# A graph layer with layernorm: the order of edge chunks and node blocks is turned to start at block 25, and the cap on runnable units goes

## The chip, the cores and the metric

The kernel runs on one core of a Trainium2 chip. The metric is the device time of one execution in microseconds (us). A second number is used here too: the span of one profiled execution, from its first to its last instruction.

## What is computed

There are N = 100000 nodes with 64 features and E = 50000 edges with 32 features. `dst` is sorted and drawn as 100000 times the square of a uniform number, so low nodes receive many more edges than high ones. Cut to what matters:

```python
msg = concatenate([x[src], edge_attr], axis=1) @ W1 + b1          # (50000, 128)
agg = segment_sum(msg, dst, num_segments=100000)                  # (100000, 128)
y   = x + concatenate([x, agg], axis=1) @ W2 + b2                 # (100000, 64)
out = (y - mean(y)) / sqrt(var(y) + 1e-5)                         # over the 64 features
```

## The kernel before

**Edges.** The 50000 edges are cut into 391 chunks of 128 and one empty one. Four chunks make a batch, two batches make a round (k = 0 to 48). GpSimd (POOL) issues 8 indirect DMAs a round, one a chunk, which gather the rows of x at `src` into `feat` (L381). `feat` holds two rounds for each half h, so the gather of round k waits for `feat_used`, that is for TensorE's transposes of round k-2 (L378). TensorE (PE) transposes a round (`turn`, L409), ScalarE (ACT) copies the result to SBUF (`keep_feat`, L556), and TensorE multiplies it by the combined weights (`message`, L417). The 512 columns of one round's z (8 chunks by 64) are then split into three bf16 parts: ACT takes the high part (`z_highs`, L578), DVE the rest (`z_rests`, L725), ACT the middle part (`z_mids`, L584), and DVE the low part (`z_lows`, L792). `ps_z` and `z_rest` are single buffers. All parts stay in SBUF in the table `z`.

**Nodes.** The nodes are cut into 98 blocks of 1024 (four groups of 256). Two blocks make a unit (u = 0 to 48). A unit loads its x (two DMAs of 256 KB on SP's queue), transposes and multiplies it (L468, L481), and adds for each group the z rows of the chunks that hold its edges. That sum is a matmul with a one-hot matrix that DVE builds (`one_hots`, L806 and the copy L809). Each group takes a first pair of chunks always, a second pair where any group of its block spans more than two chunks ("seconds", again L806 and L809, for all four groups), and further pairs one after the other through two small buffers where it spans more than four ("thirds", L830 on DVE and L521 on TensorE, for each such group alone). ACT squares and sums the 64 columns (L596), and DVE scales by the reciprocal root (`normalize`, L837 and L842). SP stores the block.

**What sets the order.** Before runs both lists backwards: round 0 takes the highest chunks, unit 0 the highest two blocks. Which units run in which round is not fixed in the code. DVE works out from `dst`, at run time, how many blocks need no chunk beyond those of the first k rounds (`open_block`, L767 and L768), cuts that to 2.125 k blocks (`AHEAD`, L770), halves it to units, and the table goes through DRAM to `units_row`. In iteration k of its loop each engine does round k's edge work in its stage and then all units from `units_row[k-3]` to `units_row[k-2]` (`for_units`, `LAG` = 2). Inside an iteration the order is:

- TensorE: `turn(k)`, `message(k-1)`, then the units.
- ACT: `keep_feat(k)` with the next `edge_attr` load behind it, `z_highs(k-1)`, `z_mids(k-2)`, then the units.
- DVE: `z_lows(k-3)`, `z_rests(k-2)`, then the units.
- POOL: only the gathers. SP: the x loads and the stores of a unit in turn.

The prediction calls the time on DVE from the start of `z_rests(i)` to the start of `z_rests(i+1)` slot i. The units of slot i are those that `units_row` adds from i-1 to i.

Of the kernel before, what the change touches and what calls it, by code (L numbers as in the profile page):

```python
# [21 lines left out]
P = 128  # L22
# [5 lines left out]
FULL_CHUNKS = E // P  # L28
LAST_CHUNK = -(-E // P) - 1
E_TAIL = E - FULL_CHUNKS * P  # L30
# [13 lines left out]
AHEAD = 2.125  # L44
# [3 lines left out]
assert BATCHES == BLOCKS == 2 * PAIRS and LAST_CHUNK < CHUNKS - 1 and BLOCKS <= P  # L48


def gnn_residual_layernorm(nc, x, src, dst, edge_attr, W1, b1, W2, b2, out, scratch):
# [4 lines left out]
    with ctx:  # L56
# [51 lines left out]
        round_no = sb("round_no", [PAIRS, 1])  # L108
# [84 lines left out]
        x_go = sem("x_loads_go")  # L193
# [30 lines left out]
        x_full = x[0:FULL_BLOCKS * BN, :].rearrange("(b g p a) c -> b p g (a c)", g=G, p=P, a=A)  # L224
        out_full = out[0:FULL_BLOCKS * BN, :].rearrange("(b g p a) c -> b p g (a c)", g=G, p=P, a=A)

        ea_full = edge_attr[(CB - 1) * P:((BATCHES - 2) * CB + CB - 1) * P, :].rearrange("(b k p) c -> b p k c", k=CB, p=P)

        def x_block(b):
            return x_full[BLOCKS - 1 - b]

        def out_block(b):
            return out_full[BLOCKS - 1 - b]

        def feat_slot(c):

            return CB - 1 - c
# [16 lines left out]
        def _(sp):  # L258
            sp.wait_ge(s_clear, 8)
            whole, cut = tail_parts(x)  # L260
            sp.dma_start(xin[0][0:TAIL_PARTS, TAIL_GROUPS, :], cut).then_inc(x_cut_loaded, 16)
            for ck, ap in ((src_ck, src), (dst_ck, dst)):
                rows = FULL_CHUNKS - 3 * P
                sp.dma_start(ck[:, 0:3, :], ap[0:3 * P * P].rearrange("(t p f) -> p t f", t=3, p=P)).then_inc(s_iload, 16)
                sp.dma_start(ck[0:rows, 3, :], ap[3 * P * P:FULL_CHUNKS * P].rearrange("(p f) -> p f", p=rows)).then_inc(s_iload, 16)
                sp.dma_start(ck[rows:rows + 1, 3, 0:E_TAIL], ap[FULL_CHUNKS * P:E].rearrange("(o f) -> o f", o=1)).then_inc(s_iload, 16)
# [7 lines left out]
            sp.wait_ge(x_cut_loaded, 16)  # L274
            sp.dma_start(xin[0][:, 0:TAIL_GROUPS, :], whole).then_inc(x_loaded[0], 16)
            sp.dma_start(xin[1][:, :, :], x_block(1)).then_inc(x_loaded[1], 16)
# [11 lines left out]
            def load_x(k, h, src_ap):  # L288
                wait_rounds(sp, x_used[h], k)
                sp.sem_inc(x_go)  # L290
                sp.dma_start(xin[h][:, :, :], src_ap).then_inc(x_loaded[h], 16)

            def free_yout(k, h):
                if not (isinstance(k, int) and k == 0):

                    sp.wait_ge(out_stored[h], 16 * k + (16 if h == 0 else 0))
# [589 lines left out]
```

## Time and profile before

| | us |
|---|---|
| median of 3 runs | 714.42 |
| their range | 713.59 to 715.35 |
| the profiled execution, its own time | 712.24 |
| its span | 710.3 |

The profile gives for each engine its busy time and the reason for the idle time ahead of its instructions. A wait on another engine names that engine. "issue" is idle time in which an engine waited for nothing that the profile shows, such as loading registers. Rows of a timeline give start, duration, engine, line, operation and its tiles, and in brackets the idle time ahead. [...]

### The profile page before, as it was taken

The numbers are of one execution on the slowest core, as the hardware profiler recorded it, in microseconds if no ns is written. First come the engines' busy times: TensorE is split into PE (matmuls) and PEld (weight loads), VectorE is DVE, ScalarE is ACT, GpSimd is POOL, SyncE is SP. The second block draws the span as 40 slices with busy tenths as digits, with TensorE's granted clock in tenths as the row PEclk, the third lists the DMA queues.
The fourth block names the chain that finished last, engine by engine and source line by source line (L and its number), as shares of the span: only waits on it lengthen the run. The fifth ranks groups of instructions, "written<-read, shape, count | busy, mean of one in ns | idle before, by whom it ended". The sixth has DMA issues, their size and how long they took to land. (4 is left out here: it accounts for less than half of the span.)

```text
span 710.3 us, 28935 instructions
## 1 busy us (share of the span) xinstructions
PE 566.6 (80%) x8370; PEld 507.2 (71%) x8371; DVE 519.7 (73%) x1820; ACT 397.4 (56%) x2012; POOL 398.9 (56%) x418
## 2 busy tenths in 40 slices
PE   1365798998888888898889888898888888873774
PEld 1355687888777877787778878787777777763653
DVE  2684677778788877778778778778888888863443
ACT  0011478777777777777777777776544445532101
POOL 5777657777757777766774777765744444000000
PEclk9955799999999999999999999999999999985555
DMA  2122345545545555545555545554433333220002
GB/s 63 33 38 38 81 123 147 136 120 132 147 117 149 127 124 138 141 122 126 142 136 136 133 120 131 139 132 114 99 83 81 81 81 96 81 59 7 2 1 60
DMA packets 168746, 71.33 MB, mean 100 GB/s; under 512 B 61570, under 2 KB 162447, under 8 KB 168720
## 3 DMA queue, kind: packets, MB, share of 16 engines
q1 hardware_dynamic: 104592, 51.74, 25.5%
q0 software_dynamic: 12544, 12.87, 9.8%
q10 hardware_dynamic: 51584, 6.41, 5.8%
q8 instruction: 13, 0.21, 0.1%
q14 instruction: 13, 0.11, 0.1%
HBM read 45.37 MB, written 25.60 MB: 100 GB/s over the span
## 5 line engine op out<-in xcount | busy, mean ns | idle before, releaser
L381 POOL DMA_INDIRECT feat<-in_x,src_idx x392 | 391.9, 1000 | 197.9 <-issue 117.7
L806 DVE TENSOR_SCALAR onehot<-node_of_col,group_base,dst_of 128x256 bf16<-128x256 bf16 x944 | 288.0, 349 | 90.8 <-issue 81.2
L490 PEld LDWEIGHTS ps_y<-z_window,onehot 128*128 128x128 bf16 x5664 | 195.1, 100 | 48.8 <-DVE z_window L809 30.2
L490 PE MATMUL ps_y<-z_window,onehot 128*128 128x64 bf16 x5664 | 213.5, 196 | 18.0 <-DVE z_window L809 14.1
L596 ACT ACTIVATE square<-ps_y 128x64 bf16<-128x64 f32 x784 | 162.1, 238 | 94.7 <-PE ps_y L481 91.9
L596 ACT ACTIVATION_READ_ACCUMULATOR square<-ps_y 128x1 f32 x784 | 159.1, 224 | 0.0
L417 PE MATMUL ps_z<-wz,feat_t 97*128 97x64 f32 x784 | 106.0, 293 | 31.5 <-DVE z_rest L725 31.4
L481 PE MATMUL ps_y<-wx,x_t 128*128 128x128 f32 x784 | 114.9, 291 | 18.5 <-ACT x_t L589 12.7
L417 PEld LDWEIGHTS ps_z<-wz,feat_t 97*128 97x128 f32 x784 | 100.3, 207 | 40.3 <-DVE z_rest L725 36.5
L809 DVE COPY z_window<-z 128x384 bf16 x472 | 121.6, 258 | 0.0
L481 PEld LDWEIGHTS ps_y<-wx,x_t 128*128 128x128 f32 x784 | 99.1, 197 | 22.3 <-ACT x_t L589 16.5
L556 ACT ACTIVATE feat_t<-ps_t 97x512 f32<-97x512 f32 x98 | 58.5, 597 | 98.2 <-PE ps_z L417 78.9
L600 ACT ACTIVATE y_sb<-ps_y 128x512 f32<-128x512 f32 x98 | 61.4, 626 | 76.6 <-DVE yout L842 76.6
L409 PE MATMUL ps_t<-ident,feat 128*97 128x128 f32 x392 | 59.7, 297 | 33.5 <-DMA feat<-in_x,src_idx 18.2
L409 PEld LDWEIGHTS ps_t<-ident,feat 128*97 128x97 f32 x392 | 48.4, 176 | 42.7 <-issue 24.6
L842 DVE TENSOR_TENSOR yout<-y_sb,rstd 128x512 f32<-128x512 f32 x100 | 64.7, 688 | 1.7
L468 PE MATMUL ps_x<-ident,xin 128*128 128x128 f32 x392 | 56.3, 291 | 8.4 <-issue 8.4
L792 DVE TENSOR_TENSOR z<-z_rest,z 128x512 f32 (+1 forms) x49 | 33.9, 692 | 38.0 <-ACT z L584 22.2
L589 ACT ACTIVATE x_t<-ps_x 128x512 f32<-128x512 f32 x98 | 53.5, 600 | 6.9 <-PE ps_x L468 6.7
L468 PEld LDWEIGHTS ps_x<-ident,xin 128*128 128x128 f32 x392 | 48.6, 156 | 9.0 <-issue 9.0
L725 DVE TENSOR_TENSOR z_rest<-ps_z,z 128x512 f32<-128x512 f32 x49 | 33.9, 691 | 13.3 <-DVE z L792 11.8
L578 ACT ACTIVATE z<-ps_z 128x512 f32 (+1 forms) x49 | 29.2, 597 | 23.7 <-issue 17.9
(113 smaller groups left out, 214.3 us busy)
## 6 DMA issues: line engine op xcount, KB each, us to landing
xin<-in_x SPq DMA_DIRECT2D x97, 256.0 KB
out<-yout SPq DMA_DIRECT2D x97, 256.0 KB
feat<-in_x,src_idx POOLq DMA_INDIRECT x392
feat<-in_edge_attr ACTq DMA_DIRECT2D x96, 64.0 KB
z<-in_src SPq DMA_DIRECT2D x1, 192.0 KB
z<-in_dst SPq DMA_DIRECT2D x1, 192.0 KB
xin<-in_x SPq DMA_DIRECT2D x1, 128.0 KB
out<-yout SPq DMA_DIRECT2D x1, 128.0 KB
```

Source lines behind the costliest of these rows:

```text
L381: nc.gpsimd.indirect_dma_start(out=feat[h][:, feat_at(k) + feat_slot(c), 0:C], out_offset=None, in_=x[:, :], in_offset=bass.IndirectOffset ...
L409: tr = nc.tensor.transpose(ps_t[h][0:F, c * P:(c + 1) * P], feat[h][:, half * CB + feat_slot(c), :], ident[:, :])
L417: mm = nc.tensor.matmul(ps_z[:, (h * CB + c) * C:(h * CB + c + 1) * C], feat_t[h][:, c * P:(c + 1) * P], wz[:, :], start=True, stop=True)
L468: tr = nc.tensor.transpose(ps_x[h][:, g * P:(g + 1) * P], xin[h][:, g, :], ident[:, :])
L481: return nc.tensor.matmul(ps_y[h][:, g * A * C:(g + 1) * A * C], x_t[h][:, g * P:(g + 1) * P], wx[:, :], start=False, stop=(g == G - 1))
L490: mm = nc.tensor.matmul(ps_y[h][:, col:col + C], onehot[h][:, g, s, a, :], z_window[h][:, g, s, part * C:(part + 1) * C], start=False, sto ...
L556: nc.scalar.activation(feat_t[h][:, :], ps_t[h][0:F, :], ACT.Copy).then_inc(feat_ready[h], 1)
L596: sq = nc.scalar.activation(square[h][:, q, :], ps_y[h][:, q * C:(q + 1) * C], ACT.Square, accum_out=sumsq[:, h, q:q + 1])
L600: nc.scalar.activation(y_sb[h][:, :, :], ps_y[h][:, :].rearrange("p (n c) -> p n c", c=C), ACT.Copy).then_inc(y_kept[h], 1)
L806: ins = nc.vector.tensor_scalar(onehot[h][:, g, s, :, :], node_of_col[:, :, :], base, dst_of[:, bass.ds(firsts[g] + (at + s), 1)], ALU.add ...
L809: nc.vector.tensor_copy(z_window[h][:, g, :, :], z[:, bass.ds(firsts[g] + at, 2), :, :].rearrange("p s q c -> p s (q c)")).then_inc(window, 1)
L842: nc.vector.tensor_tensor(yout[h][:, :, :], y_sb[h][:, :, :], rstd[:, h, :].rearrange("p (n o) -> p n o", o=1).to_broadcast([P, G * A, C]) ...
```

## The change

Both lists run forwards now and start in the middle. Round 0 takes chunks 192 to 199 and block 25 comes first. After chunk 391 and block 97 they go on with chunk 0 and block 0, and end with chunk 191 and block 24. Unit 36 is the one across the turn (blocks 97 and 0), and is now the one with the partial block. Chunks keep their places in `z`. The cap at 2.125 k blocks is gone, so each round runs every unit whose chunks are there.

```diff
-AHEAD = 2.125
+FIRST_BLOCK = 25
+FIRST_ROUND = 24
+FIRST_CHUNK = 2 * CB * FIRST_ROUND
+CUT_UNIT = (BLOCKS - 1 - FIRST_BLOCK) // 2
+TURN = PAIRS - FIRST_ROUND
...
+        def chunk_at(k, turned=False):
+            if isinstance(k, int):
+                return 2 * CB * ((k + FIRST_ROUND) % PAIRS)
+            return 2 * CB * k + (FIRST_CHUNK - (CHUNKS if turned else 0))
...
-            nc.gpsimd.memset(xin[0][:, :, :], 0.0).then_inc(s_clear, 1)
...
             link(nc.vector.tensor_scalar(open_block[:, :], open_block[:, :], -1.0, float(BLOCKS), ALU.mult, ALU.add))
-            link(nc.vector.scalar_tensor_tensor(out=open_block[:, :], in0=round_no[:, :], scalar=AHEAD,
-                                                in1=open_block[:, :], op0=ALU.mult, op1=ALU.min))
             link(nc.vector.tensor_copy(units[:, :], open_block[:, :]))
...
-            with dve.Fori(LAG + 2, PAIRS + 1) as k:
+            with dve.Fori(LAG + 2, TURN + 2) as k:
                 dve_round(k)
+            dve_round(TURN + 2)
+            with dve.Fori(TURN + 3, PAIRS + 1) as k:
+                dve_round(k, turned=True)
             dve_round(PAIRS + 1)
```

The number of gathers, of edge rounds and of units stays 392, 49 and 49. What moves is which units stand in which round, and this is a table made at run time. In the listed program the change shows in how that table is made and in the loops being cut in two at the turn.

On DVE, behind the four groups' bounds, before turns the first chunk of each group into what its block needs:

```order
L741 TENSOR_SCALAR first<-far_first 128x4
L742 TENSOR_SCALAR far_first<-far_first 128x4
L743 SCALAR_TENSOR_TENSOR first<-first,far_first 128x4
L745 CAST steps<-first 128x4
L747 TENSOR_SCALAR need<-first 128x4
L748 TENSOR_TENSOR need<-need,last 128x4
L749 TENSOR_REDUCE block_need<-need 128x1
```

After, the same place:

```order
L748 TENSOR_SCALAR first<-far_first 128x4
L750 TENSOR_SCALAR wrapped<-far_first 128x4
L751 SCALAR_TENSOR_TENSOR first<-first,wrapped 128x4
L753 TENSOR_SCALAR wrapped<-far_first 128x4
L754 TENSOR_TENSOR first<-first,wrapped 128x4
L755 CAST steps<-first 128x4
L759 TENSOR_SCALAR last<-last 128x4
L760 TENSOR_SCALAR need<-first 128x4
L761 TENSOR_TENSOR need<-need,last 128x4
L762 TENSOR_SCALAR far_first<-first 128x4
L763 SCALAR_TENSOR_TENSOR far_first<-need,far_first 128x4
L765 TENSOR_SCALAR wrapped<-need 128x4
```

Up to the reduction of `need` before has 7 operations and after 15: the 12 shown, two more on `need`, and the reduction. Two more are new on `block_base`, ahead of the bounds.

A little later on DVE, before makes the table of units, with the cap at L770:

```order
L767 TENSOR_REDUCE open_block<-ps_y 49x1
L768 TENSOR_SCALAR open_block<-open_block 49x1
L770 SCALAR_TENSOR_TENSOR open_block<-round_no,open_block 49x1
L772 CAST units<-open_block 49x1
L773 TENSOR_SCALAR units<-units 49x1
```

After:

```order
L787 TENSOR_REDUCE open_block<-ps_y 49x1
L788 TENSOR_SCALAR open_block<-open_block 49x1
L789 CAST units<-open_block 49x1
L790 TENSOR_SCALAR units<-units 49x1
L791 MEMSET units_row 1x2
```

The row with `round_no` is gone, and nothing else in the making of the table changes.

## Rows read from the trace of the kernel before

**Rows 1.** The page's busy times of the whole span by engine.
```profile
PE 566.6 (80%) x8370; PEld 507.2 (71%) x8371; DVE 519.7 (73%) x1820; ACT 397.4 (56%) x2012; POOL 398.9 (56%) x418
```
**Rows 2.** Waits of DVE from 90 to 632 us: total, times, longest.
```profile
DVE onehot L806 <- issue: 75.6, 92, 1.2
...
DVE onehot L806 <- PE ps_y L490: 0.7, 1, 0.7
```
**Rows 3.** DVE's timeline: `z_rest` 12 and 13, the two ends of slot 12.
```profile
188.71 0.69 DVE L725 TENSOR_TENSOR z_rest<-ps_z,z 128x512 f32<-128x512 f32 x1 [0.26 <-DVE z L792]
...
207.79 0.69 DVE L725 TENSOR_TENSOR z_rest<-ps_z,z 128x512 f32<-128x512 f32 x1 [0.26 <-DVE z L792]
```
**Rows 4.** Groups of the whole span: count, busy us, mean ns, idle before them.
```profile
L809 DVE COPY z_window<-z 128x384 bf16 x472 | 121.6, 258 | 0.0
L830 DVE TENSOR_SCALAR onehot_x<-node_of_col,group_base,dst_of 128x256 bf16<-128x256 bf16 x38 | 12.2, 346 | 18.1 <-PE ps_y L521 16.5 <-issue 1.5
```
**Rows 5.** POOL's timeline: first gathers of rounds 4, 17 and 48, and the last.
```profile
55.43 0.94 POOL L381 DMA_INDIRECT feat<-in_x,src_idx  x1 [0.30 <-issue]
...
208.27 0.94 POOL L381 DMA_INDIRECT feat<-in_x,src_idx  x1 [5.95 <-PE ps_t L409]
...
587.57 0.94 POOL L381 DMA_INDIRECT feat<-in_x,src_idx  x1 [6.03 <-PE ps_t L409]
...
596.48 1.07 POOL L381 DMA_INDIRECT feat<-in_x,src_idx  x1 [0.30 <-issue]
```
**Rows 6.** DVE's timeline, the start: a table step, `z_rest` 2 and 3.
```profile
46.62 0.16 DVE L743 SCALAR_TENSOR_TENSOR first<-first,far_first 128x4 f32<-128x4 f32 x1
...
64.99 0.69 DVE L792 TENSOR_TENSOR z<-z_rest,z 128x512 f32 x1 [8.03 <-ACT z L584]
65.94 0.69 DVE L725 TENSOR_TENSOR z_rest<-ps_z,z 128x512 f32<-128x512 f32 x1 [0.26 <-DVE z L792]
...
78.94 0.62 DVE L806 TENSOR_SCALAR onehot<-node_of_col,group_base,dst_of 128x256 bf16<-128x256 bf16 x2 [3.39 <-PE ps_y L481]
...
90.86 0.69 DVE L725 TENSOR_TENSOR z_rest<-ps_z,z 128x512 f32<-128x512 f32 x1 [0.26 <-DVE z L792]
```
**Rows 7.** DVE's timeline, the end: `z_rest` 46 to 48, then unit 48.
```profile
633.80 0.69 DVE L725 TENSOR_TENSOR z_rest<-ps_z,z 128x512 f32<-128x512 f32 x1 [0.26 <-DVE z L792]
...
643.85 0.69 DVE L725 TENSOR_TENSOR z_rest<-ps_z,z 128x512 f32<-128x512 f32 x1 [0.26 <-DVE z L792]
...
650.31 0.69 DVE L725 TENSOR_TENSOR z_rest<-ps_z,z 128x512 f32<-128x512 f32 x1
...
654.40 0.60 DVE L806 TENSOR_SCALAR onehot<-node_of_col,group_base,dst_of 128x256 bf16<-128x256 bf16 x2 [2.01 <-issue]
...
672.12 0.60 DVE L806 TENSOR_SCALAR onehot<-node_of_col,group_base,dst_of 128x256 bf16<-128x256 bf16 x2 [1.55 <-issue]
...
700.14 0.24 DVE L837 RECIPROCAL rstd<-std 128x16 f32<-128x16 f32 x1
700.42 1.29 DVE L842 TENSOR_TENSOR yout<-y_sb,rstd 128x512 f32<-128x512 f32 x2
```
**Rows 8.** Stretches: length; busy of PE, PEld, DVE, ACT, POOL; PEclk, DMA share, GB/s.
```profile
208.48:219.36 10.88, 9.51 (x146) 8.63 (x146) 8.51 (x30) 8.09 (x42) 8.03 (x9) 1.00 0.53 127
554.59:570.90 16.31, 13.61 (x242) 12.01 (x242) 14.05 (x54) 8.11 (x44) 7.85 (x8) 1.00 0.35 88
36.27:66.00 29.73, 17.35 (x73) 15.44 (x73) 18.46 (x75) 6.13 (x11) 22.64 (x24) 0.50 0.27 41
655.00:700.00 45.00, 32.10 (x414) 26.66 (x414) 22.14 (x83) 2.94 (x18) 0.00 (x0) 0.58 0.01 2
```
**Rows 9.** Timelines of TensorE (first row) and ACT in slot 13: one z's chain.
```profile
208.54 2.00 PE L417 MATMUL ps_z<-wz,feat_t 97*128 97x64 f32 x16 [0.63 <-DVE z_rest L725]
...
211.70 0.60 ACT L578 ACTIVATE z<-ps_z 128x512 f32 x1 [0.41 <-issue]
212.19 0.62 ACT L584 ACTIVATE z<-z_rest 128x512 f32 x1
```

More of the change, by code:

```diff
@@ L301, in store, with store_round, load_round @@
                 sp.dma_start(dst_ap, yout[h][:, :, :].rearrange("p (g a) c -> p g (a c)", g=G)).then_inc(out_stored[h], 16)
[L303 to L304 removed]
+            def store_round(k, at, cut=0):
                 for h in range(2):
[L306 removed]
+                    free_yout(k, h, cut)
                 for h in range(2):
[L308 removed]
+                    store(k, h, out_blocks[2 * k + at + h])
             for h in range(2):
                 sp.sem_inc(yout_free[h])
[L312 to L318 removed]
+            def load_round(k, at):
+                for h in range(2):
+                    load_x(k, h, x_blocks[2 * k + at + h])
+            low, high = FIRST_BLOCK, FIRST_BLOCK - BLOCKS
+            load_round(1, low)
+            load_round(2, low)
+            store_round(0, low)
+            with sp.Fori(2, CUT_UNIT - 1) as k:
+                load_round(k + 1, low)
+                store_round(k - 1, low)
+            sp.wait_ge(x_used[0], CUT_UNIT)
+            whole, cut = tail_parts(x)
+            sp.dma_start(xin[0][0:TAIL_PARTS, TAIL_GROUPS, :], cut).then_inc(x_cut_loaded, 16)
+            load_x(CUT_UNIT, 1, x_blocks[0])
+            sp.wait_ge(x_cut_loaded, 16)
+            sp.dma_start(xin[0][:, 0:TAIL_GROUPS, :], whole).then_inc(x_loaded[0], 16)
+            store_round(CUT_UNIT - 2, low)
+            load_round(CUT_UNIT + 1, high)
+            store_round(CUT_UNIT - 1, low)
+            load_round(CUT_UNIT + 2, high)
+            for h in range(2):
+                free_yout(CUT_UNIT, h)
+            sp.wait_ge(out_ready[0], CUT_UNIT + 2)
             whole, cut = tail_parts(out)
@@ L322, in _ @@
             sp.dma_start(cut, yt[0:TAIL_PARTS, TAIL_GROUPS, :]).then_inc(out_stored[0], 16)
-            store(0, 1, out_block(1))
-            with sp.Fori(2, PAIRS - 1) as k:
-                top = sp.snap(BLOCKS - 2 * k)
-                for h in range(2):
-                    load_x(k + 1, h, x_full[top - (3 + h)])
-                store_round(k - 1, top + 1)
-            store_round(PAIRS - 2)
-            store_round(PAIRS - 1)
+            store(CUT_UNIT, 1, out_blocks[0])
+            with sp.Fori(CUT_UNIT + 2, PAIRS - 1) as k:
+                load_round(k + 1, high)
+                store_round(k - 1, high, cut=1)
+            store_round(PAIRS - 2, high, cut=1)
+            store_round(PAIRS - 1, high, cut=1)
             sp.wait_ge(out_stored[0], 16 * (PAIRS + 1))
@@ L621, in _ @@
                 act.sem_inc(squared[h])
-            act.wait_ge(s_clear, 8)
-            load_ea_first()
-            load_ea(0, 1)
+            act.wait_ge(s_clear, 7)
+            for h in range(2):
+                load_ea(0, h)
             act.wait_ge(s_const, 13)
@@ L755, in _ @@
             link(nc.vector.tensor_tensor(extra[:, :], last[:, :], first[:, :], ALU.subtract))
[L756 removed]
+            link(nc.vector.tensor_scalar(extra[:, :], extra[:, :], 0.0, None, ALU.max))
             link(nc.vector.tensor_copy(steps[:, G + 2:STEP], extra[:, :]))
```

177 lines of the change are left out of this document (83 added, 94 removed).

## Prediction

> **What bounds the kernel now.** I read the busy times first [rows 1], where TensorE leads with 80% and DVE has only 73%. The waits say otherwise. From 90 to 632 us DVE waited 0.7 us in all for another engine, and everything else is its own issue time of at most 1.2 us a piece [rows 2]. DVE is never kept waiting there, so it sets the pace. The stretches agree [rows 8]: a slot with one unit takes 10.88 us, of which DVE is busy 8.5 and pays its register loads in the rest. The slot of two units from 188.71 to 207.79 takes 19.1 [rows 3]. So a light unit costs DVE 19.1 - 10.9 = 8.2 us and the fixed part of a slot 2.7. A slot with one unit that has seconds in both blocks takes 16.3 [rows 8], so that unit costs 13.6, and one with seconds in one block 10.9 (halfway).
>
> From `dst` of the reference one can count what each group needs. In before, units 0 to 37 are light, 38 and 39 have seconds in one block, 40 to 48 in both, 20 blocks or 80 extra pairs, and there are 19 third pairs, 18 of them in unit 48. The trace has 472 = 392 + 80 window copies and 38 = 2 x 19 third one-hots [rows 4], so the count holds. As a test of the prices: `z_rest` 2 starts at 65.9, and slots 2 to 45 are 44 x 2.7 + 38 x 8.2 + 2 x 10.9 + 8 x 13.6 = 561 us, plus 5.8 by which slot 2 (24.9 us, two units [rows 6]) exceeds 19.1. That gives 632.7, and the trace has `z_rest` 46 at 633.80 [rows 7].
>
> The gathers are not the bound there. Eight take 10.0 us (596.48 + 1.07 - 587.57), and round 17 starts at 208.27 after waiting 5.95 for TensorE, 0.5 us behind `z_rest` 13 [rows 3, 5]. So the gather of round k starts no earlier than `z_rest`(k-4) + 0.5: POOL can run about two rounds ahead and no more. The end of before is serial: unit 48 starts at 654.4, its last one-hots end at 700.1 [rows 7], and TensorE has a granted clock of 0.58 there [rows 8].
>
> **What the change does to the slots.** The same count in the new order gives this. Slots 0 to 2 have no unit. Slots 3 to 25 have 36 light units: 10 slots with one and 13 with two (the cap would have forbidden most of these). Slots 26 to 30 have none, since block 0 alone takes 40 chunks, five rounds. Slot 31 has unit 36 (blocks 97 and 0, 14 thirds), slot 34 unit 37 (blocks 1 and 2, 5 thirds). Units 38 to 45 (seconds in both blocks) stand in slots 37, 39, 41, 42, 44, 45, 46 and 48. Slots 32, 33, 35, 36, 38, 40, 43 and 47 are empty. After slot 48 come units 46 (seconds in one block), 47 and 48 (light). DVE's whole work is the same but for one block's seconds (84 pairs instead of 80). So nothing is saved in work, and the question is when DVE is idle. Only a better fill can gain.
>
> **The sum,** by `z_rest` of each slot.
>
> - Start. Slot 2 is empty now. `z_rest` 3 waits for gather 4, which starts at 55.43 [rows 5] and ends 10.0 later. From the end of gather 3, at that same 55.4, to `z_rest` 2 it took 10.5 us [rows 6]. So `z_rest` 3 comes at 76.0. The ten small operations added to the table (0.2 us each with their gaps, after the 0.16 of a neighbour) and the shorter clearing of buffers lie under the 8.03 us that DVE waits before that [rows 6]. If that cover were gone they would cost 2 us.
> - Slots 3 to 25: 23 x 2.7 + 36 x 8.2 = 357.3, and 6 for the first two units at the low clock, as in slot 2 before (DVE waits 3.39 once in it [rows 6]). `z_rest` 26 is at 439.
> - The turn. Gather 30 starts at `z_rest` 26 + 0.5, gathers 30, 31 and 32 take 10.1 each, and `z_rest` 31 follows the end of the last by 10.5: 41 us for five slots in which DVE has 13.5 us of work. This is the first loss, 28 us. At 480.
> - Slot 31. Unit 36's block 0 has no row of its own kind in the middle of a run, but it is the second block of unit 48 before, from 672.12 to 700.14: 28.0 us [rows 7]. Block 97's half costs 6.8 + 3 (its neighbour there had a wait for TensorE) and the scaling 0.8. With the fixed part 41. The bounds: 10 less if TensorE runs at its full clock, 3 more. I take the slow row since TensorE comes out of 41 us at low load. At 521.
> - Empty slots 32 and 33. An empty slot is no longer 2.7, because the one `ps_z` and `z_rest` make a chain: message, high part, middle part, low part, next rest. In slot 13 it runs from `z_rest` at 207.79 through 208.54, 211.70 and 212.81 [rows 3, 9], and the next rest could start 1.0 later, so 6.0 us at full clock. Slot 47 took 6.5, slot 46 10.1 [rows 7], both at the low clock and one behind a late TensorE. I take 6.5: 13 us, at 534.
> - Slot 34: unit 37's block 1 is the first block of unit 48 before, 17.7 us (654.40 to 672.12 [rows 7]). With block 2 (7.3) and 2.7 it is 27.7. Then slots 35 and 36: 13. At 575.
> - Slots 37 to 48: 8 x 16.3 + 4 x 6.5 = 156.4. At 731.5.
> - Units 46, 47, 48 with the last `z_lows`: 1.2 + 10.9 + 16.4 = 28.5. At 760.
> - From DVE's last scaling but one (ends at 701.7 [rows 7]) before needs 8.6 us to its end at 710.3. The same here: 768.6.
>
> The profiled execution took 712.24 us for a span of 710.3, 1.9 more, and the median of the runs is 0.3% above it: (768.6 + 1.9) x 1.003 = **773 us**. So the tail of before is indeed saved (after the last `z_rest` it had 60 us, now 16.3 + 28.5 + 8.6 = 53 with four units in them), but the heavy unit is only moved. The turn costs 28 us of idle time, and eight empty slots cost 3.8 us more each than a fixed part, 30 us together.
>
> The gathers' price of 10.1 rests on rows with DVE little used. In the busy stage POOL's issues stretch (1.10 and 1.07 against 0.94 us); eight at 1.07 + 0.3 would be 11.0. [...]
>
> **Rivals.**
>
> 1. TensorE becomes the bound in the second half. In the light rounds of the start (36 to 66 us) its clock is 0.50, in the full slots 1.00 [rows 8]. A slot with seconds has 13.61 us of TensorE at the full clock. At the low one this is at most 27.2, and halfway 20.4, 4.1 over DVE's 16.3. In ten such slots this makes 41 us more: 814. Against it: before's slot 2 found the clock again within one unit. [...] Chance 0.08.
> 2. The chain of empty slots is hidden, and the thirds run at the full clock: 30 + 10 us less, 733. For it: TensorE and ACT have time to spare there. Against: slot 47 before. Chance 0.08.
> 3. The other side, faster: the gathers set the pace, and not DVE. Then their last ends at 597.5 as before, and behind it stand 10.5 + 16.3 + 28.5 + 8.6, so the span is 661 and the time 666. It needs two-unit slots (19.1 us) to fit into gather rounds of 10 to 11 us. It decides where a slot on DVE falls below a gather round, and 13 slots in a row of 23 do not. Chance 0.04.
> 4. The idle time of the turn is caught up by work queued behind it, and it comes out even, at 714. No such work exists, as all runnable units have run by then: 0.01.
>
> **How the numbers follow.** My own case has 0.79, at 773, from 748 (thirds fast, chain 6.0, start 6 less) to 800 (two empty slots as slot 46 before, the others 8). Runs of this kernel can tell 0.3% (2 us). Faster takes rival 3: 0.04. Same 0.01. Slower 0.95. The range of 8 in 10 is 736 to 808: it leaves out rivals 3 and 4 and most of 1 and 2.
>
> **What would show it.** Right: `z_rest` 26 near 439 with slots of 19 us ahead of it, five slots without window copies that take 41 us, DVE waiting there for ACT's middle part, one slot of about 41 us with 28 third one-hots, the last round of gathers from 660 to 670, and a last stage with three units in a row. Wrong: windows on DVE that follow another table, two-unit slots over 20 us (then TensorE or a load of x binds), or a `z_rest` 26 later than 450. `z_rest` 48 should start near 715; if it starts before 690, the waits of empty slots were priced too high. If the span is below 710, DVE was not the bound.

## The result, and the profile after

| us | before | after |
|---|---|---|
| median | 714.0 of 4 runs | 789.32 of 4 runs |
| range | 713.09 to 715.35 | 784.93 to 791.47 |
| the profiled execution, its own time | 712.24 | 789.05 |
| its span | 710.3 | 787.1 |

The change makes the kernel slower: the ratio is 1.1045, with a 95% interval of 1.0994 to 1.1096. The prediction had 773 us with 736 to 808 around it. What is called TensorE's full clock here is a PEclk of 1.00, and the low clock one of 0.50, as in the first and the third line of [rows 8]. The page of the changed kernel, its busy times and three of the rows that cut the span into 40 slices (19.7 us each; a digit is the busy share in tenths, and under PEclk the granted clock of TensorE in tenths of its full speed):

```profile
PE 626.2 (80%) x8418; PEld 551.2 (70%) x8419; DVE 522.8 (66%) x1837; ACT 398.3 (51%) x2012; POOL 392.5 (50%) x417
...
PE   1537899888898888988889767687787898787885
DVE  3682577787888788888788314534446577687766
...
PEclk9999899999999999999999655656758879898678
```

DVE has 3.1 us more work than before [rows 1] and is idle for 73.7 us more (264.3 us of the span for 190.6). In the second of the three rows it falls to 3 and 1 from 433 us on: that is the turn. The 4 and 5 behind it are the slot of the heavy unit 36. In the third, TensorE's clock falls with it and comes back only in part. The 9s at the start of this row are not to be trusted: up to 80 us a message of after takes 3.5 to 3.7 us, as long as at the low clock (3.68 us in slot 28, 2.00 at the full one). TensorE is busy 60 us longer for almost the same number of matmuls, since many of them run slower: one matmul of a message takes 330 ns in the mean over the span, and 293 in before.

The waits of DVE over the whole span of after say what the idle time is (in total, times, longest):

```profile
DVE z L810 <- ACT z L592: 88.0, 15, 8.5
DVE onehot L824 <- issue: 75.0, 96, 3.0
DVE onehot L824 <- PE ps_y L505: 24.3, 8, 5.5
```

And of before:

```profile
DVE onehot L806 <- issue: 81.2, 97, 2.0
DVE z L792 <- ACT z L584: 22.2, 4, 8.4
...
DVE onehot L806 <- PE ps_y L490: 3.6, 2, 3.0
```

The wait of `z_lows` for ACT's middle part grew by 65.8 us, from 4 times to 15. These are the slots with no unit, in which the chain of one z is bare. The wait of a unit's first one-hots for TensorE's sums grew by 20.7 us, from 2 times to 8. Issue fell by 6.2. Together that is 80 us for 73.7 of added idle time; in the rest, waits that shrank (the issue ahead of `z_lows` alone by 5.0) outweigh those that grew. So there are two losses, a large one by the empty slots and a smaller one by a late TensorE.

The slots, by the starts of `z_rest` in DVE's timeline of after:

```profile
436.47 0.69 DVE L730 TENSOR_TENSOR z_rest<-ps_z,z 128x512 f32<-128x512 f32 x1 [0.26 <-DVE z L810]
...
476.24 0.69 DVE L730 TENSOR_TENSOR z_rest<-ps_z,z 128x512 f32<-128x512 f32 x1 [0.25 <-DVE z L810]
...
486.00 0.65 DVE L824 TENSOR_SCALAR onehot<-node_of_col,group_base,dst_of 128x256 bf16<-128x256 bf16 x2 [5.55 <-PE ps_y L505]
...
520.18 0.69 DVE L730 TENSOR_TENSOR z_rest<-ps_z,z 128x512 f32<-128x512 f32 x1 [0.26 <-DVE z L810]
...
579.75 0.69 DVE L730 TENSOR_TENSOR z_rest<-ps_z,z 128x512 f32<-128x512 f32 x1 [0.25 <-DVE z L810]
...
587.22 0.63 DVE L824 TENSOR_SCALAR onehot<-node_of_col,group_base,dst_of 128x256 bf16<-128x256 bf16 x2 [3.25 <-PE ps_y L505]
...
599.12 0.69 DVE L730 TENSOR_TENSOR z_rest<-ps_z,z 128x512 f32<-128x512 f32 x1 [0.26 <-DVE z L810]
...
732.06 0.69 DVE L730 TENSOR_TENSOR z_rest<-ps_z,z 128x512 f32<-128x512 f32 x1
```

| slots of after | length, us | predicted |
|---|---|---|
| 3 to 25 | `z_rest` 3 at 74.6, 26 at 436.5 | 76.0, 439 |
| 26 to 30, empty | 6.0, 7.6, 7.6, 8.4, 10.1: 39.8 | 41 |
| 31, unit 36 | 43.9 | 41 |
| 32, 33, empty | 7.1, 7.6 | 6.5 each |
| 34, unit 37 | 28.3 | 27.7 |
| 35, 36, empty | 8.9, 7.6 | 6.5 each |
| 37 to 47 | 152.3 | 140.1 |
| `z_rest` 48 to the end of the span | 55.0 | 53.4 |

The windows of after, in the order of [rows 8]: most of the last slot of two light units, the turn in two pieces, the heavy slot 31, slot 37 (a unit with seconds behind an empty slot), slot 38 (empty), slot 42 (a unit with seconds behind another).

```profile
420.00:440.00 20.00, 17.37 (x270) 14.94 (x269) 15.10 (x55) 14.51 (x80) 9.32 (x10) 1.00 0.49 124
440.00:460.00 20.00, 14.36 (x60) 12.72 (x60) 4.15 (x6) 5.73 (x10) 15.12 (x17) 0.51 0.24 45
460.00:480.00 20.00, 11.23 (x50) 10.18 (x49) 5.14 (x15) 4.62 (x8) 15.12 (x17) 0.50 0.19 39
476.20:520.20 44.00, 33.36 (x407) 28.15 (x408) 23.41 (x82) 5.72 (x23) 16.54 (x17) 0.62 0.14 35
579.80:599.10 19.30, 17.27 (x244) 14.97 (x242) 13.99 (x53) 6.90 (x35) 14.28 (x14) 0.80 0.30 68
599.10:605.10 6.00, 3.58 (x24) 2.91 (x24) 1.41 (x3) 3.57 (x12) 2.83 (x4) 0.94 0.40 96
650.20:666.50 16.30, 13.65 (x242) 11.97 (x242) 14.07 (x53) 8.18 (x43) 7.85 (x8) 1.00 0.34 89
```

Slots 37 and 42 hold the same kind of unit and the same DVE work (13.99 and 14.07 us). The one behind an empty slot has a mean clock of 0.80 and takes 19.4, the other has 1.00 and takes the 16.3 of before. Four units with seconds stand behind an empty slot with nothing else in theirs (slots 37, 39, 41 and 44: 19.4, 19.8, 19.4, 19.3). Slot 46 also has such a unit and stands behind a full slot; it takes 18.0, at a mean clock of 0.91. In the first half of the turn DVE works 4.15 us of 20, and TensorE's clock is 0.51.

### The profile page after: what moved, and what is told of

The parts are those of the page before. It is cut to its first block and busy times, and to the rows that moved or that the text cites. A ratio compares the mean times of both kernels' runs of the same rounds, so it can differ in the third digit from the quotient of the medians.

```text
span 787.1 us, 28599 instructions
## 1 busy us (share of the span) xinstructions
PE 626.2 (80%) x8418; PEld 551.2 (70%) x8419; DVE 522.8 (66%) x1837; ACT 398.3 (51%) x2012; POOL 392.5 (50%) x417
## 5 line engine op out<-in xcount | busy, mean ns | idle before, releaser
L399 POOL DMA_INDIRECT feat<-in_x,src_idx x392 | 386.5, 986 | 293.8 <-PE ps_t L424 169.1
L505 PE MATMUL ps_y<-z_window,onehot 128*128 128x64 bf16 x5712 | 231.4, 198 | 30.6 <-DVE z_window L827 27.8
L505 PEld LDWEIGHTS ps_y<-z_window,onehot 128*128 128x128 bf16 x5712 | 203.2, 101 | 73.0 <-DVE z_window L827 57.0
L432 PE MATMUL ps_z<-wz,feat_t 97*128 97x64 f32 x784 | 126.9, 330 | 25.9 <-DVE z_rest L730 25.9
L432 PEld LDWEIGHTS ps_z<-wz,feat_t 97*128 97x128 f32 x784 | 121.4, 244 | 35.0 <-DVE z_rest L730 31.5
L424 PE MATMUL ps_t<-ident,feat 128*97 128x128 f32 x392 | 74.8, 341 | 57.7 <-DMA feat<-in_x,src_idx 26.5
L424 PEld LDWEIGHTS ps_t<-ident,feat 128*97 128x97 f32 x392 | 58.8, 207 | 69.6 <-DMA feat<-in_x,src_idx 30.3
L483 PE MATMUL ps_x<-ident,xin 128*128 128x128 f32 x392 | 59.3, 301 | 2.8 <-issue 2.8
L483 PEld LDWEIGHTS ps_x<-ident,xin 128*128 128x128 f32 x392 | 51.7, 163 | 3.7 <-issue 3.7
L730 DVE TENSOR_TENSOR z_rest<-ps_z,z 128x512 f32<-128x512 f32 x49 | 33.9, 691 | 12.8 <-DVE z L810 11.6
L492 PE MATMUL ps_y<-b2rows,ones_bf 65*128 65x512 bf16 x98 | 40.0, 408 | 1.1 <-issue 1.1
```

The costliest lines, as they stand in the source:

```text
L399: nc.gpsimd.indirect_dma_start(out=feat[h][:, feat_at(k) + c, 0:C], out_offset=None, in_=x[:, :], in_offset=bass.IndirectOffsetOnAxis(ap=s ...
L424: tr = nc.tensor.transpose(ps_t[h][0:F, c * P:(c + 1) * P], feat[h][:, half * CB + c, :], ident[:, :])
L432: mm = nc.tensor.matmul(ps_z[:, (h * CB + c) * C:(h * CB + c + 1) * C], feat_t[h][:, c * P:(c + 1) * P], wz[:, :], start=True, stop=True)
L483: tr = nc.tensor.transpose(ps_x[h][:, g * P:(g + 1) * P], xin[h][:, g, :], ident[:, :])
L505: mm = nc.tensor.matmul(ps_y[h][:, col:col + C], onehot[h][:, g, s, a, :], z_window[h][:, g, s, part * C:(part + 1) * C], start=False, sto ...
```

## The experiments

The comparison of each run is with runs of the kernel before on the same chip, whose medians lay between 711.8 and 712.9.

### A small edit that the experiments share

In the experiments the start of a round's loop over units, which comes out of the table, is held at 0 or above, in one of two ways. Both were first put into the changed kernel alone, so that each later form has its own base. First, the loads of the table with an assertion on the value:

```diff
-                row, engines=[kind], min_val=0, max_val=PAIRS,
-                skip_runtime_bounds_check_because="the table is made within these bounds")
+                row, engines=[kind], min_val=0, max_val=PAIRS)
```

> The changed kernel with one difference: the two values of the unit table are asserted to lie within 0 and 49 where each engine loads them. The other experiments carry the same assertion, so this is their base. Expected: 789 us as the changed kernel, within 3 us, since the loads happen once a round and DVE pays at most some 0.05 us for one more register operation. If it is over 5 us slower, the experiments have to be read against it and not against the kernel as changed.

Measured: 805.01 us (801.62 to 809.06), ratio 1.1286 [1.1218, 1.1354]. The expectation missed by 16 us. In the trace the slots with one light unit take about 11.15 us instead of 10.88, and those with two 19.4 instead of 19.1. The difference is idle time of DVE that the profile calls issue: ahead of the `z_lows` at 317.73 us it is 0.94 us, where after has 0.36 (310.76), and ahead of the first one-hots behind it 0.69, where after has 1.00. That is 0.27 us in all, and since DVE is the bound there, all of it shows. The 0.05 us that the expectation gives to one register operation stands in no run by itself: the maximum of the next form, one in each round with units, added 1.4 us in all, which is within the noise. Behind the turn some slots are longer than that alone makes them: 42 has 18.3 and 45 has 19.8, where after has 16.3 in both. Their mean granted clock is 0.91 and 0.83, where after has 1.00. Why it is lower there was not tried out. So forms with the assertion are compared only among each other.

Second, one register maximum:

```diff
+        unit_from = {e.engine: e.alloc_register(f"unit_from_{e.engine.name}") for e in (nc.tensor, nc.scalar, nc.vector)}
...
-                with eng.Fori(done, now) as u:
+                eng.reg_alu(unit_from[eng.engine], done, 0, ALU.max)
+                with eng.Fori(eng.snap(unit_from[eng.engine], min_val=0, max_val=PAIRS), now) as u:
```

> The changed kernel, and in place of the assertion one register operation: the start of each round's loop over units is raised to at least 0, in rounds that have units. This is the base for the runs beside it. Expected: 789 us within 3, since the assertion cost DVE 0.29 us in each slot (11.15 against 10.88), some 16 us in all, and this one stands only in the 32 rounds with units.

Measured: 790.71 us (787.89 to 792.15), ratio 1.1092 [1.1041, 1.1144], span 789.4. This is as expected, 1.4 us above after, with nearly the same slots, and it is the base of the forms whose names begin with f and g.

### The cap alone, in both orders

The forms with the assertion came first. The order of before without its cap (e2; the cut shows the cap, the assertion is in it too, as in e3 and e1):

```diff
-AHEAD = 2.125
+AHEAD = 1000.0
```

> The kernel before with its cap set so high that it never acts, and the backward order kept. Theory (front-loading the units is what costs): 37 units run in the first 26 slots, later slots have 12 empty ones among them, and units with seconds follow empty slots at a low clock: 763 by the slot prices, 775 with 3 us for each such unit, against 714 before. Rival (the cap is worth little in any order, the turn at block 25 is the harm): within 10 us of 714.

Measured: 785.92 us, ratio 1.1035 [1.0978, 1.1092]. It is 11 us slower than expected; the expectation had left out the assertion. The order is that of before and the loss is that of after: two-unit slots of 19.3 us early, then 11 slots without a unit (29, 33, 36, 38, 40, 41 and 43 to 47) of 6.2 to 9.5 us, and five units with seconds behind them in slots of 19.9 to 20.4 us. Its page shows the same fall of the clock, late instead of in the middle (its row of the clock):

```profile
PEclk9999899989999899899999998698798876855565
```

The order of before with a cap of 2.0 k blocks, which lets in at most one unit a round on the average (e3):

```diff
-AHEAD = 2.125
+AHEAD = 2.0
```

> The kernel before with a cap of 2.0 in place of 2.125 blocks a round. Then slots 2 to 47 have one unit each and none of slots 46 and 47 is empty ahead of the heavy unit 48. Theory (an empty slot costs 6 to 10 us and not the 2.7 of a fixed part): three empty slots gone, each for a slot in which the same units fit: 702 by the slot prices, 9 to 12 us below 714. Rival (empty slots only fill idle time): 714 within 3, or slower, since units come later.

Measured: 724.09 us, ratio 1.0185 [1.0112, 1.0258]. Its four runs lie between 718.5 and 728.1. It is 22 us above the expectation, which left out the assertion. Against e2, which also has it, the cap is worth 62 us in this order.

The changed kernel with such a cap (e1):

```diff
+AHEAD = 2.0
...
+            link(nc.vector.tensor_scalar(wrapped[0:PAIRS, 0:1], blocks_left[0:PAIRS, :], -AHEAD, AHEAD * BLOCKS, ALU.mult, ALU.add))
+            link(nc.vector.tensor_tensor(open_block[:, :], open_block[:, :], wrapped[0:PAIRS, 0:1], ALU.min))
```

> The turned order with a cap back: at most 2.0 k blocks after k rounds, so nearly every slot has one unit, and units are left over for the turn. Theory (the loss comes from where the units stand: five slots without work at the turn, eight empty ones behind it): by the slot prices the stage is full up to the last few rounds, unit 36 runs in a full stage at the full clock, and the time falls from 789 to about 713 us (705 to 722). Rival (the turned order itself costs, by its loops in two parts, the wrapped table and the light blocks at its end): it stays above 765.

Measured: 745.15 us, ratio 1.0487 [1.0415, 1.056], 60 us under its base of 805. The sign of the gain was as the theory had it, and the rival (above 765) fell. The gain was 60 us where the theory had 76. The level missed by 32 us, of which the assertion, left out of the expectation, is some 20 (f1 below is the same form without it). Unit 36 did not run at the full clock either: its slot takes 40.3 us, at a mean clock of 0.67.

Then the last two with the register maximum instead. The changed kernel with the cap (f1):

> The turned order with a cap of 2.0 blocks a round, as in e1, with the light clamp and not the assertion. e1 took 745 us, of which the assertion is 14 to 16 us: expected 729 to 731 here. Against the base of 791 this is what the cap is worth in the turned order, 60 us; against the 703 us of the backward order with the same cap it is what the turned order costs, 26 us. If it stays at 740 or more, the assertion cost less there than I took off.

Measured: 725.2 us (724.25 to 733.87), ratio 1.0207 [1.0149, 1.0264]: the cap is worth 790.7 - 725.2 = 65 us in the turned order. That is 4 to 6 us under the expectation, which took 14 to 16 us off for the assertion where it was 20 here. The row of the clock on its page:

```profile
PEclk9855599999999999999999999995789997998778
```

Its slots 3 to 42 each have a unit (5 and 9 have two), and the fall of the clock in the middle shrinks from eight slices at 0.7 or less to two. It still has the heavy unit, now in slot 37 at 38.2 us, and two empty slots near the end.

The order of before with the cap at 2.0 (f3):

> The kernel before with a cap of 2.0 in place of 2.125 blocks a round, built with the light clamp and not the assertion. Theory (the slots before the end cost what their units cost, and an empty slot 6 to 10 us): with the assertion's 0.29 us a slot taken off, the span of the run with it, 716.6, becomes about 699, so the time is 702 us, 1.5% below before. Rival (the gain is only an artefact of reading slots): 713 within 2.

Measured: 703.41 us (700.27 to 705.75, 6 runs), ratio 0.9883 [0.9847, 0.9919]. This is as expected, 1.2% below before and the shortest time of all forms. The last `z_rest`s of its DVE timeline, 46 to 48:

```profile
592.15 0.69 DVE L727 TENSOR_TENSOR z_rest<-ps_z,z 128x512 f32<-128x512 f32 x1 [0.26 <-DVE z L794]
...
608.54 0.69 DVE L727 TENSOR_TENSOR z_rest<-ps_z,z 128x512 f32<-128x512 f32 x1 [0.26 <-DVE z L794]
...
625.79 0.69 DVE L727 TENSOR_TENSOR z_rest<-ps_z,z 128x512 f32<-128x512 f32 x1
```

`z_rest` 48 starts at 625.79 instead of 650.31 [rows 7], because one unit fewer stands ahead of it. Behind it the span has 72.5 us left instead of 60.0. The two empty slots of before, 46 and 47 with 10.1 and 6.5 us, are gone: 46 takes 16.4 with its unit and 47 takes 17.2. The chain of z, bare for 11.1 us over two fixed parts in before, is covered, and that is nearly the whole of the 12.0 us between the spans. The heavy unit is still last, and no form here moved it forward in this order. Against the turned order with the same cap (f1) this is 22 us less, and 25.4 between the two spans. By the slots about 6 of these lie at the start (f1 has four units done 6 us later), 6.3 in f1's empty slots 43 and 47, and some 9 in its slots 39, 42, 44 and 46, which take 19.2, 17.5, 19.3 and 17.8 where 16.3 is due. The other 4 were not looked for.

Read together, the forms part the two halves of the change (median us; each row is compared within itself):

| | no cap | cap 2.0 |
|---|---|---|
| order of before, assertion | 785.9 | 724.1 |
| turned order, assertion | 805.0 | 745.2 |
| order of before, maximum | not run | 703.4 |
| turned order, maximum | 790.7 | 725.2 |

To drop the cap costs 60 to 65 us in every row that has both, and to turn the order costs 19 to 22 us in every column and form that has both. By this reckoning about a quarter of the 75 us between the two kernels is the turned order, and the rest is the cap of 2.125 that went.

To tell the cap from the register maximum, the kernel before with the maximum alone, its cap at 2.125:

> The kernel before with the same small edit as the other forms of this set (the first unit of a round goes through one register maximum with 0 ahead of the loop over units), and its cap left at 2.125. It tells how much of the 703.4 us measured with the cap at 2.0 is the cap. Theory (the gain is the cap's, the maximum costs a little): in the order of after the maximum cost 1.4 us (790.7 against 789.3), so 713 to 716 here, and slots with one unit stay at 10.9 us. Rival (the maximum, or what it does to the loop's start, brings part of the gain): below 711, with z_rest 48 earlier than 650.3 in the profile.

Measured: 712.91 us (711.09 to 714.78, 12 runs), ratio 1.0016 [0.9992, 1.0041], with slots of 10.9 us. Its two last `z_rest`s:

```profile
645.77 0.69 DVE L727 TENSOR_TENSOR z_rest<-ps_z,z 128x512 f32<-128x512 f32 x1 [0.26 <-DVE z L794]
652.22 0.69 DVE L727 TENSOR_TENSOR z_rest<-ps_z,z 128x512 f32<-128x512 f32 x1
```

The empty slots are there (10.0 and 6.5 us). The maximum costs about a microsecond, within the noise, and the gain of f3 is the cap's.

### What an empty slot waits for

In after, ACT does `keep_feat(k)` and the next `edge_attr` load first, then `z_highs(k-1)` and `z_mids(k-2)`. In an empty slot the middle part was what DVE waited for. The form f4 does the z parts first (from here on the cuts leave out the register maximum, which all these forms have):

```diff
-                edge_round(k, turned)
...
+                z_highs(k - 1, turned)
+                for h in range(2):
+                    keep_feat(k, h)
+                    load_ea(k + 1, h, turned)
```

> The changed kernel with ACT's order inside a round turned about: middle part first, then high part, then the two copies of feat_t with their edge_attr loads. Theory (an empty slot lasts as long as the chain rest, message, copies, high, middle, low): the chain loses the two copies and the middle part, 12 empty slots get 1.5 to 2.5 us shorter, 15 to 25 us less than the base: 765 to 774. Rival (it is the edge_attr load, issued behind the copies, for which TensorE waits in empty slots, 12 times 14.7 us in all): the load comes later now and nothing is gained, 789 or more.

Measured: 794.37 us, ratio 1.1149 [1.1099, 1.1199], 3.7 above its base. The theory fell, and the rival stood. Slots 38, 40 and 43 did shrink, from 6.0 to 3.7 us, but the units behind them took 22.3 to 22.6 instead of 19.3 to 19.8. DVE's waits from 440 to 790 us in f4:

```profile
DVE z_rest L735 <- ACT z L588: 29.1, 10, 5.0
DVE onehot L829 <- PE ps_y L507: 28.2, 6, 7.8
DVE z L815 <- ACT z L594: 28.0, 12, 5.6
```

And TensorE's, from 440 to 800:

```profile
PE ps_t L426 <- DMA feat<-in_edge_attr: 30.6, 11, 3.1
```

In after, over the same stretch, this wait is half as long:

```profile
PE ps_t L424 <- DMA feat<-in_edge_attr: 14.7, 12, 2.0
```

The load of `edge_attr` is issued by ACT behind its copies. With the copies later, the load is later, and TensorE waits for it. So I read two rings of about the same length in an empty slot: the chain of z, and load, transposes, copies, next load. f4 loosened the first one, and the wait moved into the other and into the next unit's slot. Loosening both was not tried.

### Do the gathers set the pace behind the turn?

The form f6 leaves out every second gather, half of the rows of x at `src`; what TensorE does is the same.

```diff
-                wait_rounds(pool, gathered[h], k, 16 * CB)
+                wait_rounds(pool, gathered[h], k, 16 * CB // 2)
-                for c in range(CB):
+                for c in range(CB // 2):
...
-                pe.wait_ge(gathered[h], 16 * CB * (k + 1))
+                pe.wait_ge(gathered[h], 16 * CB // 2 * (k + 1))
```

> The changed kernel with two gathers of four left out in each half round (the rows of x of half the edges are missing from the result), so POOL needs 5 us a round and not 10. Theory (DVE and its chain set the pace, and the gathers only the last slots of the turn): slots 29, 30, 32 and 35 fall to 7.6 or less, 5 to 8 us in all: 783 to 787 against 791. Rival (the gathers set the pace of the second half): slots 26 to 48 shrink throughout and the time falls by over 20 us.

Measured: 779.08 us (776.69 to 779.57), ratio 1.0929 [1.0899, 1.096], 11.6 under the base. The expected gain was 4 to 8 us, and the rival's over 20. Of the 11.6 some 4 lie ahead of `z_rest` 2 (62.7 instead of 66.9) and 3 in slot 4, which the expectation had left out. In the turn slots 29 and 30 take 7.6 us each instead of 8.3 and 10.2, slot 31 takes 41.7 instead of 43.5, and from slot 35 on every slot is as in the base, within 0.2 us. The theory had slot 35 fall to 7.6 as well; it stayed at 8.95. So the gathers bind at the start, in the last two empty slots of the turn and at slot 31 only. With half of them gone the turn still takes 36.5 us, against 39.7.

### TensorE's clock

In an empty slot TensorE has only the transposes of a round and a message. These rows of TensorE's timeline stand at the first empty slots (436 to 447 us) and in slot 37:

```profile
437.22 2.00 PE L432 MATMUL ps_z<-wz,feat_t 97*128 97x64 f32 x16 [0.58 <-DVE z_rest L730]
...
441.24 2.02 PE L424 MATMUL ps_t<-ident,feat 128*97 128x128 f32 x8 [2.02 <-DMA feat<-in_edge_attr]
443.18 3.68 PE L432 MATMUL ps_z<-wz,feat_t 97*128 97x64 f32 x16
...
580.50 3.68 PE L432 MATMUL ps_z<-wz,feat_t 97*128 97x64 f32 x16 [0.45 <-DVE z_rest L730]
583.97 1.91 PE L483 MATMUL ps_x<-ident,xin 128*128 128x128 f32 x8
585.68 0.63 PE L492 MATMUL ps_y<-b2rows,ones_bf 65*128 65x512 bf16 x1
```

The message takes 2.00 us at the full clock and 3.68 at 0.50, and in slot 37 it, the x transposes and the bias all run at the low one. At the full clock the transposes take 1.04 and the bias 0.38 us (slot 45 of after). So they end about 2.8 us later than they would, and DVE waits 3.25 us for the sum. Two forms try to hold the clock with matmuls whose result nothing reads. f5 puts six of 512 columns behind each message past the turn:

```diff
+                for _ in range(warm):
+                    nc.tensor.matmul(ps_idle[:, :], ones_bf[:, :], b2rows[:, :, :].rearrange("p n c -> p (n c)"),
+                                     start=True, stop=True)
```

> The changed kernel with six more matmuls of 512 columns (bf16, results not used) behind the messages of every round past the turn: 1.3 us of TensorE at the full clock, 2.6 at the low one. Theory (the 16 us that the forecast missed are units that follow an empty slot and find TensorE at a low clock, 19.4 against 16.3 us): the granted clock past the turn rises from 0.6-0.8 towards 1.0, such slots fall to 16.3 to 17 and empty ones to 6: 10 to 20 us less, 770 to 780. Rival (those 3 us are no matter of the clock but of the order of waits behind an empty slot): slots stay at 19 and the time rises by up to 1.3 us a round, to 800.

Measured: 806.01 us, ratio 1.1318 [1.1269, 1.1367]. The theory fell: in the slots with a unit from 31 to 44 the mean clock stayed between 0.65 and 0.83, and the added work stood, at the low clock, ahead of the units' own. Here slot 42, which follows a slot with a unit, took 20.3 us at 0.83 too. DVE's wait for it, with the count and the longest:

```profile
DVE onehot L834 <- PE ps_y L512: 41.0, 10, 8.1
```

The form g1 puts 24 of them into empty rounds alone, at the end of the round:

```diff
+            with pe.Fori(TURN + 2, PAIRS - 1) as k:
+                edge_round(k)
+                done, now = read_units(mybir.EngineType.PE, k - LAG)
+                with pe.If(now < done + 1):
+                    for _ in range(FILL):
+                        nc.tensor.matmul(...)
+                run_units(pe, done, now, unit)
```

The theory was the low clock: if messages, x transposes and the bias take 3.68, 1.91 and 0.63 us behind an empty slot, against 2.00, 1.04 and 0.38, then with the clock held the slots 39, 41 and 44 fall from 19.4 to 16.3 to 17 us, and the time is 795 to 815 us because of the filling.

> The changed kernel with 24 matmuls of 512 columns (bf16, results not used) in the rounds past the turn that have no unit, and in no other. In f5 the added matmuls stood ahead of every unit and ran at the low clock themselves, so that run could not tell the clock from the work. [...] Rival (the 3 us come from the order of waits behind an empty slot): slots 39, 41, 44 stay at 19 to 20.

Measured: 796.99 us (794.2 to 804.16), ratio 1.1203 [1.1147, 1.1259]. It is 6.3 above its base and wasn't meant as a gain: what counts is the slots of units with seconds. The profiled execution is the slowest of the four, 804.16. Windows of g1, slot 41 (a unit behind an empty slot) and the stretch of slots 38 and 39; then TensorE's rows of the two fills, and DVE's first one-hots of slot 41:

```profile
648.90:667.00 18.10, 16.50 (x260) 13.65 (x257) 14.00 (x54) 6.89 (x35) 11.41 (x12) 1.00 0.32 71
610.90:642.90 32.00, 29.96 (x292) 22.14 (x290) 15.40 (x55) 10.47 (x47) 15.58 (x16) 0.73 0.26 59
```

```profile
613.49 9.21 PE L568 MATMUL ps_idle<-b2rows,ones_bf 65*128 65x512 bf16 x24
...
645.50 5.35 PE L568 MATMUL ps_idle<-b2rows,ones_bf 65*128 65x512 bf16 x24
```

```profile
655.17 0.66 DVE L836 TENSOR_SCALAR onehot<-node_of_col,group_base,dst_of 128x256 bf16<-128x256 bf16 x2 [2.03 <-PE ps_y L509]
```

Where the fill ahead ran at the full clock (slots 37, 41, 44), the unit's slot has a clock of 1.00 and takes 18.1 us instead of 19.4. That is between the theory's 16.3 to 17 and the rival's 19 to 20. Slot 46, which in after took 18.0, takes 16.4 at 1.00. The first message of slot 41 starts only when the fill is over (at 651.56, 2.7 us behind `z_rest`, where it starts 0.7 behind it in after), and DVE waits 2.03 us for the sums. So some 2 us of the 18.1 are, as I count it, the fill's own lateness, and less those the slot is about the 16.3 of a unit with seconds. In slot 39 the clock fell during the fill, which took 9.21 us instead of 5.35, and the slot 26.0. So the low clock is the likely cause of the three microseconds: the lengths of TensorE's rows add up to 2.8 of them, and slots at 1.00 never took 19. It is not shown by a slot that follows an empty one and takes 16.3, since no form here had the clock back there without something else in TensorE's way.

## Why the prediction was right, point by point

**What bounds before.** Right. With the cap at 2.0 and at 2.125 the light slots stay at 10.9 us, and an added 0.27 us on DVE (the assertion) lengthens the light slots by as much.

**The table of units.** Right. The window copies are 476 = 392 + 84, and the third one-hots again 38:

```profile
L827 DVE COPY z_window<-z 128x384 bf16 x476 | 120.6, 253 | 0.0
...
L848 DVE TENSOR_SCALAR onehot_x<-node_of_col,group_base,dst_of 128x256 bf16<-128x256 bf16 x38 | 12.8, 350 | 17.1 <-PE ps_y L536 15.7 <-issue 1.1
```

The empty slots are those named, and the two heavy units stand in slots 31 and 34.

**Start and light stage.** Right within 2.5 us, `z_rest` 26 at 436.5 for 439. The 6 us for the low clock came out in size, and only in part for the reason given. Slot 3, with its transposes of x (1.91 us) and its message (3.5 us) at the low clock, took 10.6. Slot 4 took 16.6, 5.7 more than 10.9. In it DVE waited 2.0 and 2.4 us for sums of TensorE, which itself stood still for 2.0 and 1.2 us for nothing that the profile shows, and 2.2 us for SP. In f6, with half of the gathers, slot 4 took 14.0. No run parts these causes.

**The turn.** Right, 39.8 us for 41. The prediction let three gather rounds of 10.1 us and a chain of 10.5 set it. Gather 30 starts at 436.99, 0.5 behind `z_rest` 26, the three rounds take 30.3, and `z_rest` 31 follows 8.9 behind them, where the forecast had 10.5. What the prediction did not see is how near the second bound is: f6 took half the gathers away, and the turn lost only 3.2 us. At the low clock an empty slot of 7.6 us gives nearly the same sum, and the gathers add to the last two of the five.

**Slot 31.** 43.9 us for 41, the upper bound of the term (3 more). DVE waits 5.55 us at its first sums, where TensorE had waited 3.49 us for a gather and worked at the low clock (0.50 from 480 to 486 us). The lower bound, 10 less at the full clock, didn't come in f1 either, where a unit was ahead of the heavy slot: 38.2 us. Most of this unit goes one pair after the other, and in that stage TensorE's clock falls: in f1 it is 1.00 up to 484 us and 0.50 from 486.5 on, behind single groups that wait for DVE and a gap of 1.95 us. f1, slot 37, the whole slot and one of its groups of 12 third matmuls:

```profile
469.10:507.40 38.30, 28.59 (x405) 23.42 (x404) 23.16 (x82) 6.99 (x31) 7.89 (x8) 0.73 0.16 39
```

```profile
488.12 1.06 PE L539 MATMUL ps_y<-z,onehot_x 128*128 x12 [0.44 <-DVE onehot_x L853]
```

**Empty slots.** 6.0 to 8.9 us for 6.5; the eight behind slot 31 take 55.2 us for the 52 of the sum. They are of two kinds: 6.0 where the message still runs at the full clock (2.00 us; slots 38, 40 and 43, behind a unit), and 7.6 at 0.50. Slots 32 and 35, behind the two heavy units, took 7.1 and 8.9 at 0.74 and 0.71. Slot 27:

```profile
442.40:450.10 7.70, 6.56 (x29) 5.66 (x27) 1.42 (x3) 2.31 (x4) 5.87 (x7) 0.50 0.23 45
```

The 6.5 us was slot 47 of before, at 0.50 too. It is the last slot, with no next round in it: ACT takes the high part 0.1 us behind the message (first two rows, before). In slot 28 of after a copy of `feat_t` for the next round stands between them, and the high part starts 0.9 behind the message (last three rows, after):

```profile
644.69 3.65 PE L417 MATMUL ps_z<-wz,feat_t 97*128 97x64 f32 x16 [3.75 <-DVE z_rest L725]
648.44 0.60 ACT L578 ACTIVATE z<-ps_z 128x512 bf16<-128x512 f32 x1 [5.80 <-PE ps_z L417]
...
450.81 3.68 PE L432 MATMUL ps_z<-wz,feat_t 97*128 97x64 f32 x16 [0.50 <-DVE z_rest L730]
454.59 0.60 ACT L571 ACTIVATE feat_t<-ps_t 97x512 f32<-97x512 f32 x1 [1.11 <-PE ps_z L432]
455.36 0.60 ACT L586 ACTIVATE z<-ps_z 128x512 f32 x1 [0.18 <-issue]
```

That is 0.8 of the 1.2 us between the two slots. So the price was read from the one slot that has no copies in its chain. In f4, which moves them behind, slot 27 took 6.6. Slot 47 of after, the last one again, took 6.0.

**Slots 37 to 48.** This is the term that was mis-sized most. The sum had 16.3 us for each unit with seconds, from a row at the full clock, and 140.1 us up to `z_rest` 48. It took 152.3. Rival 1 named the reason, TensorE at the low clock, and priced it at 4.1 us in ten slots. It came in four slots at 3.0 to 3.5 us, and in slot 46 at 1.7. Of the three slots that follow a unit, 42 and 45 took 16.3, and slot 46 took 18.0 at 0.91 with transposes and bias at the low clock, though a full slot stands ahead of it. So the rival was half right: it was no bound for the stage but a tax on each unit behind an empty slot, and now and then on another. The prediction held the two apart as cases with chances of their own, where one belonged into the sum of the other. In slot 37 (mean 0.80) the clock comes back only behind the message, the transposes and the bias, and that is too late for the first sums on which DVE waits. How busy TensorE is does not tell its clock here: it is busy 13.65 of 16.30 us in slot 42, at 1.00, and 6.56 of 7.70 us in the empty slot 27, at 0.50.

**The end.** `z_rest` 48 at 732.1 for 715, and 55.0 us behind it for 53.4. The miss of the whole is 787.1 - 768.6 = 18.5 us of span: 4.8 up to `z_rest` 37 (2.9 in slot 31, 5.3 in the empty slots 32, 33, 35 and 36, 0.6 in slot 34, less what the start and the turn were shorter), 12.2 in slots 37 to 47, and 1.6 at the end. The error is 16 of 75 us, and it would have been larger but for the start and the turn, too long by 3.7 us together, and the empty slots 38, 40, 43 and 47, too long by 2.1: that part of the agreement is luck.

**The last gathers.** The prediction had the last round at 660 to 670. It starts at 677.12 and ends with this row of POOL's timeline:

```profile
686.01 1.06 POOL L399 DMA_INDIRECT feat<-in_x,src_idx  x1 [0.31 <-issue]
```

It follows the slots, so it is late by what they are. In the turn a single gather took 0.94 to 1.08 us, with 0.3 between them, so a round took 10.1. One of the prediction's rows, eight in 10.0 us from 587.57, was not beside a little used DVE, as it says, but in before's full slot 44; the price is the same. In the light stage ahead of the turn single ones took up to 1.40 us. No run shows why, and the turn hung on the gathers by 3 us only.

**Rivals 2 to 4.** None happened. The chain of the empty slots wasn't hidden, the thirds ran at the low clock (0.51 from 498 to 519.5 us of after), DVE and not the gathers set the pace of the light stage, and nothing queued made good the turn.

## What to carry to other kernels

Running everything as soon as it can run doesn't help a stage whose bound is already busy; it uses up the work that would have covered a later latency. Here, a cap that spreads the units one to a round was worth 60 to 65 us in either order, and tightening it from 2.125 to 2.0 gave the best kernel of the set, 703.4 us. An idle stretch cost twice here: its own time (39.8 us for the five slots of the turn), and a low TensorE clock for the first work behind it (slot 37: 0.80 and 19.4 us; slot 42, behind a unit: 1.00 and 16.3). Price the unit behind a gap with rows at the low clock, and not only the gap. And take the price of a gap from a slot that has all the work of a gap in it, not from the last one.

## What the runs showed of the hardware

- TensorE's granted clock was 0.50 in the empty slots 27 and 28 of after, although TensorE was busy for 6.56 of 7.70 us in the first with f32 matmuls, and it came back within a slot with a unit (slot 37: mean 0.80; slot 42: 1.00). It can also fall in a full slot: 0.91 in slot 46 of after, 0.83 in slot 42 of f5.
- Back-to-back matmuls of 512 bf16 columns don't always hold it: in g1 one fill of 24 took 9.21 us and another 5.35, the first at a mean clock of 0.73 for its two slots.
- The profile's clock can be wrong at the start: after shows 1.00 up to 80 us, while its messages take 3.5 to 3.7 us as at the low clock (2.00 at the full one).
- The assertion on the two values of the table cost DVE, the bound, 0.27 us for each slot with one light unit (11.15 for 10.88), and the kernel as a whole became 16 us slower (805.0 for 789.3). Past the turn slots grew by more than this, at a lower granted clock, and the cause of that is open. Three pairs of forms that differ in assertion or maximum alone lie 14 to 21 us apart. The maximum itself cost 1.1 to 1.4 us in all, which is within the noise.
- Of the third pairs in a stage those behind the first group ran at the low clock: 12 of their matmuls took 1.03 to 1.11 us, in after as in f1, and 0.94 in the first group of f1's slot 37, at 0.98 (484 to 486.5 us). In that slot the clock had been 1.00 before, and from 486.5 us on it was 0.50.
